# A four-layer attention stack: row extremes and divisions moved to GpSimd, exponentials on the way out of PSUM, more warming products, and new orders on every engine

## The chip, the cores and the metric

One Trainium2 chip, all 8 of its cores, one launch. Every core runs the same program on two of 16 sequences, without exchange between cores. The metric is the device time in microseconds of the slowest core, as the median of the runs. Lower is better.

## The reference

Input x is 16 sequences of 128 tokens by 256 features, with a context of the same size. Eight residual steps follow, each on the layer-normalised x, all in float32. Cut to what matters:

```python
x = x + L0_xattn(ln(x), ctx)      # 16 heads of 16; relu(fc) of both sides; p = softmax(q k / 4)
x = x + L0_ffn(ln(x))             # one of 8 low-rank updates per token
x = x + L1_xattn(ln(x), ctx, seg) # 16 heads over a latent of 64, rope, a window mask
x = x + L1_ffn(ln(x))             # "1f": causal attention of 16 heads of 16, then 8 experts
x = x + L2_xattn(ln(x), ctx)      # one head
x = x + L2_ffn(ln(x))             # one product with binarised weights
x = x + L3_xattn(ln(x), ctx)      # 32 heads of 8, causal and padded
x = x + L3_ffn(ln(x))             # 640 wide, relu squared, ternarised weights
# every attention: softmax(scores + mask, axis=-1) @ v
```

## The kernel before, in words

Each core holds two streams (its two sequences) and all weights in SBUF. Nothing loops over tiles: the work is cut into named jobs such as `('3 s', 0, 1)` (layer 3, scores, stream 0, second pair of groups), and four lists written out by hand, `PE_ORDER`, `DVE_ORDER`, `ACT_ORDER` and `POOL_ORDER`, say in which order TensorE, VectorE, ScalarE and GpSimd do their parts of them. Each engine is in order, so an instruction that waits holds up all that stand behind it in its list. The lists interleave the two streams so that one works while the other waits.

TensorE's results go to two rings of PSUM banks: `score`, two banks of 128x1024 (scores, wide products), and `general`, four of 128x512. The jobs take the banks of a ring in the order of `PE_ORDER`; a job waits in `free_bank` (L1036) until the bank's last user has emptied it. `filled` and `moved` are the waits of the readers for a filled and an emptied bank.

A step `ask` takes mean and variance of x on VectorE (L700 to L705), GpSimd raises the variance to the power -1/2 (L451), and a step `z` normalises on VectorE (L715). `zT` is its transposition through TensorE (L1014) with a copy out on ScalarE (L514).

An attention works by groups of 8 heads (`ATTENTIONS`: two each in layers 0, 1 and 1f, one head in layer 2, four in layer 3, for each stream), each group in two halves of 4 heads (128x512). Before the change:

- `s`: TensorE writes scores of a group to a score bank. In layers 1, 1f, 2 and 3 VectorE runs `rank` (L743), one pass of 128x128 a head, which scales by a negative factor, adds the mask, writes the rows to SBUF (`prob_rows`) and keeps the row's smallest value (`peak`). In layer 0 it only reduces the bank (L732).
- ScalarE takes the exponential of (peak - row), one 128x128 instruction a head, because its bias is one value per row and head (L581).
- In layer 1 VectorE then adds up, inverts and multiplies the rows (`1 p`, L846 to L848). In the other layers a column of ones in the values carries the sum, and VectorE divides at the end (`ao`, L763, L765).
- `t`: TensorE transposes a half (four 128x128 products with the identity, L1014) into a general bank, and it is copied to `probs`, by ScalarE (L598) or, for the second half in layers 1f and 3, by VectorE (L836, `COPIED_BY_VECTOR`).
- `av`: TensorE weighs the values, `ao` turns the narrow result back.

`prep 2` and `prep 3` are VectorE's passes that binarise and ternarise weights (L791 to L794, L802 to L808), `prep sums` the sums they need. `WARM` says how many products of a matrix of ones with itself TensorE does when a job's bank is free and before it waits for the job's operands (L1036); their results are overwritten.

## Time and profile before

| | |
|---|---|
| runs | 218.28, 217.21, 216.46 us; median 217.21 |
| the profiled execution | 215.79 us; span of its slowest core, 4: 214.0 us |
| spans of the cores | 210.2 to 214.0 us |
| busy on core 4 | PE 176.2, PEld 131.3, DVE 137.5, ACT 113.7, POOL 28.8 us |
| chain that ended last | PE 49%, ACT 23%, DVE 13%, issue 9%, POOL 3%, DMA 2% |

PE is TensorE's products, PEld its weight loads (they overlap PE), DVE VectorE, ACT ScalarE, POOL GpSimd. A product in float32 shows as two records, a transposition as one. Busy time is the time in which at least one instruction of the engine ran, so it says nothing of who waits for whom; the waits stand in square brackets in a timeline, with what ended them.

### The profile page before, as it was taken

To read this page: it belongs to the slowest core of one execution; us is meant where nothing else is said; L and a number is where in the kernel's file an instruction comes from. 1 tells how busy PE (TensorE), PEld (TensorE's weight loads), DVE (VectorE), ACT (ScalarE), POOL (GpSimd) and SP (SyncE) were. 2 spreads that over 40 slices of the span, in tenths; PEclk is the share of its full clock that TensorE was granted. 3 is DMA by queue.
4 is the path that set the end of the run, shared out by engine and by line. 5 is a ranking of instruction groups with operands and counts; after the bars stand their busy time and mean duration, and the time that the engine had idled before them with its cause. 6 is when DMAs were issued, how large, how long until landed. Compare 5 with 4: busy or idle time off the path is not lost.

```text
span 214.0 us, 3747 instructions; the slowest of 8 cores (210.2 to 214.0 us)
## 1 busy us (share of the span) xinstructions
PE 176.2 (82%) x1224; PEld 131.3 (61%) x1224; DVE 137.5 (64%) x559; ACT 113.7 (53%) x325; POOL 28.8 (13%) x64
## 2 busy tenths in 40 slices
PE   7766999997899898895775998798967687786884
PEld 7655979664568666483564755655745354464883
DVE  1035255878869998888535686899363877884231
ACT  0442978863356975813868424114342879993130
POOL 3035832120100000101000201110131130001100
PEclk9797699999999999998896799999996999999699
DMA  6989999997000000000000000000000000000001
GB/s 158 249 137 319 224 404 301 349 318 250 13 0 0 3 2 0 0 2 3 0 0 5 0 0 0 0 0 3 0 0 2 0 3 2 5 0 0 3 0 49
DMA packets 5747, 14.98 MB, mean 70 GB/s; under 512 B 2528, under 2 KB 4192, under 8 KB 5216
## 3 DMA queue, kind: packets, MB, share of 16 engines
q1 hardware_dynamic: 5440, 14.33, 23.1%
q10 hardware_dynamic: 288, 0.41, 0.5%
q8 instruction: 10, 0.16, 0.3%
q14 instruction: 9, 0.07, 0.1%
HBM read 14.48 MB, written 0.26 MB: 69 GB/s over the span
## 4 chain that ended last, share of the span: by engine, by line
PE 49%; ACT 23%; DVE 13%; issue 9%; POOL 3%; DMA 2%; DVEq 0%; POOLq 0%; ACTq 0%
ACT prob_rows L581 15%; PE general_psum L1029 9%; PE general_psum L1014 9%; PE score_psum L1029 7%; PE general_psum L1021 5%; PE score_psum L1273 3%; PE score_psum L1021 3%; PE score_psum L1050 2%; POOL rstd L451 2%; ACT probs L598 2%; PE general_psum L1289 2%; DVE prob_rows L743 2%; DMA x_in<-in_x 2%; PE general_psum L1225 1%; ACT narrow_out L514 1%
## 5 line engine op out<-in xcount | busy, mean ns | idle before, releaser
L581 ACT ACTIVATE prob_rows<-prob_rows,peak 128x128 f32<-128x128 f32 x130 | 39.7, 394 | 5.9 <-DVE peak L743 5.9
L1014 PE MATMUL general_psum<-const,prob_rows 128*128 128x128 f32 x194 | 28.6, 288 | 8.3 <-ACT prob_rows L581 7.9
L1014 PEld LDWEIGHTS general_psum<-const,prob_rows 128*128 128x128 f32 x194 | 23.0, 148 | 15.2 <-issue 13.8
L451 POOL TENSOR_TENSOR rstd<-var_eps,minus_half 128x1 f32<-128x1 f32 (+1 forms) x18 | 10.6, 588 | 123.8 <-DVE var_eps L705 121.3
L743 DVE CUSTOM_DVE_ANT_0 prob_rows<-score_psum,mask 128x128 f32<-128x128 f32 x98 | 21.5, 286 | 2.3 <-PE score_psum L1173 1.5
L514 ACT ACTIVATE zT<-general_psum 128x256 f32<-128x256 f32 x20 | 7.7, 383 | 24.4 <-PE general_psum L1014 21.5
L598 ACT ACTIVATE probs<-general_psum 128x512 f32<-128x512 f32 (+1 forms) x30 | 15.6, 572 | 4.2 <-PE general_psum L1014 4.1
L1029 PE MATMUL score_psum<-wm,zT 128*128 128x512 f32 x32 | 14.4, 597 | 0.0
L836 DVE COPY probs<-general_psum 128x512 f32<-128x512 f32 x12 | 8.3, 690 | 7.1 <-PE general_psum L1014 7.0
L514 ACT ACTIVATE big<-general_psum 128x512 f32<-128x512 f32 x16 | 8.8, 593 | 5.5 <-PE general_psum L1014 4.6
L743 DVE DVE_READ_ACCUMULATOR2_ANT peak<- 128x1 f32 x130 | 10.8, 83 | 0.0
L715 DVE TENSOR_SCALAR z<-x,mean_var,rstd 128x256 f32<-128x256 f32 x14 | 6.5, 467 | 5.4 <-POOL rstd L451 5.3
L1014 PE MATMUL general_psum<-const,z 128*128 128x128 f32 x28 | 5.6, 283 | 5.1 <-DVE z L715 5.1
L1029 PEld LDWEIGHTS score_psum<-wm,zT 128*128 128x128 f32 x32 | 5.8, 190 | 6.2 <-issue 6.2
L1225 PE MATMUL general_psum<-probs,values 128*32 128x128 f32 x256 | 9.5, 279 | 0.1
L823 DVE TENSOR_SCALAR big<-general_psum,w,const 128x128 f32<-128x128 f32 x8 | 2.7, 404 | 10.5 <-PE general_psum L1021 10.5
L723 DVE TENSOR_TENSOR x<-x,general_psum 128x256 f32<-128x256 f32 x10 | 4.2, 419 | 7.1 <-PE general_psum L1029 6.3
L581 ACT ACTIVATE prob_rows<-score_psum,peak 128x128 f32<-128x128 f32 x32 | 8.6, 411 | 0.0
L1151 PEld LDWEIGHTS score_psum<-kcT,big 128*128 128x128 f32 x64 | 7.4, 192 | 1.7 <-DVE probs L754 1.1
L743 DVE CUSTOM_DVE_ANT_0 prob_rows<-score_psum,causal 128x128 f32<-128x128 f32 x32 | 7.0, 286 | 2.1 <-PE score_psum L1050 2.1
L1014 PE MATMUL general_psum<-const,big 128*128 128x128 f32 x32 | 5.3, 278 | 3.7 <-DVE big L765 2.1
L1225 PEld LDWEIGHTS general_psum<-probs,values 128*32 128x32 f32 x256 | 7.1, 111 | 2.0 <-issue 1.7
(225 smaller groups left out, 370.7 us busy)
## 6 DMA issues: line engine op xcount, KB each, us to landing
wm<-in_wm SPq DMA_DIRECT2D x1, 3072.0 KB, 29.5
w1o<-in_w1o SPq DMA_DIRECT2D x1, 2560.0 KB, 18.2
w1q<-in_w1q SPq DMA_DIRECT2D x1, 1280.0 KB, 13.7
w3f<-in_w3f SPq DMA_DIRECT2D x1, 1280.0 KB, 17.2
w1f<-in_w1f SPq DMA_DIRECT2D x1, 840.0 KB, 20.6
w<-in_w SPq DMA_DIRECT2D x1, 832.0 KB, 29.3
w<-in_w SPq DMA_DIRECT2D x1, 768.0 KB, 8.3
rows<-in_rows SPq DMA_DIRECT2D x1, 652.0 KB, 10.5
```

The lines of the kernel that those rows point to most:

```text
L451: G.tensor_tensor(rstd[s][:, 0:n], var_eps[s][:, 0:n], minus_half[:, 0:n], ALU.pow).then_inc(power_out[s], 1)
L514: S.activation(out, source(bank), ACT.Copy).then_inc(emptied(*job), 1)
L581: ins = S.activation(rows_p[:, own], source[:, own], ACT.Exp, scale=-1.0, bias=top[:, i:i + 1])
L598: S.activation(probs_of(s, layer, g, a)[:, 0:n], bank[:, 0:n], ACT.Copy)\
L715: V.tensor_scalar(z[s][:, :], source[s][:, :], mean_var[s][:, 0:1], rstd[s][:, 0:1], ALU.subtract, ALU.mult)\
L743: ins = V.tensor_tensor_reduce(out=out[:, own], in0=bank[:, own], in1=mask[:, :], scale=-SCALE[layer], scalar=-3.0 * MASKED, op0=ALU.add, ...
L836: V.tensor_copy(probs_of(s, layer, g, 1), bank[:, :]).then_inc(emptied(*job), 1)
L1014: ins = T.transpose(bank[:, b * P:b * P + P], source[:, b * P:b * P + P], ident)
L1021: ins = T.matmul(bank[:, m * P:m * P + P], w[:, b * cols + m * P:b * cols + m * P + P], actT[:, b * P:b * P + P], start=(b == 0), stop=(b ...
L1029: ins = T.matmul(out, actT[:, b * P:b * P + P], w[:, b * cols + at:b * cols + at + wide], start=(b == 0), stop=(b == n - 1))
L1151: ins = T.matmul(bank[:, i * P:(i + 1) * P], big[s][:, h * P:h * P + P], kcT[s][:, :], start=True, stop=True)
L1225: ins = T.matmul(bank[SLOT * row:SLOT * (row + 1), at * P:(at + 1) * P], values[s][:, v * SLOT:(v + 1) * SLOT], held[:, i * P:i * P + P], ...
```

## The change

The softmax of layers 0, 1f and 3 is cut differently. The extreme is taken off the rows first, by GpSimd in 1f and 3 (half a group, 128x512, an instruction) and by VectorE in layer 0 (a whole group out of PSUM, after the reduction). The rows are transposed as they are, and ScalarE takes the exponential while it moves the transposed half out of PSUM, one 128x512 instruction. VectorE's copies are gone. Layers 1 and 2 keep their exponentials on the rows; in layer 1 GpSimd multiplies by the inverse that VectorE made. `WARM` grows from 9 products ahead of one job to 62 ahead of 25 jobs. All four lists are new. The diff, cut:

```diff
-WARM = {('0 zT', 0): 9}
+WARM = {('0 zT', 0): 12, ('0 ref rows', 0): 3, ('0 v', 0): 1, ('0 k', 1): 1, ('0f zT', 0): 2, ('0f onehot', 1): 2,
+        ('1f rows', 0): 1, ('1f s', 0, 0): 2, ('1f kq', 1): 3, ('1f t', 0, 0, 0): 2, ('1f t', 0, 1, 0): 2,
+        ('1f ao', 0, 0): 1, ('3 v', 0): 1, ('1f t', 1, 1, 0): 1, ('2 s', 0, 0): 3, ('1f m', 1, 1): 3,
+        ('2 av', 0, 0): 3, ('2f zT', 0): 4, ('2 s', 1, 0): 3, ('2 t', 1, 0): 2, ('3 s', 0, 0): 2, ('3 t', 0, 1, 0): 3,
+        ('3f zT', 0): 1, ('3 ao', 1, 1): 1, ('3f h', 1): 3}
...
-COPIED_BY_VECTOR = {("3", 1), ("1f", 1)}
+EXP_ON_ROWS = {"1", "2"}
...
# GpSimd, new
+                elif stage == "s":
+                    g = of[1]
+                    top, job = peak_of(s, layer, g), (name, s, g)
+                    for a in range(2):
+                        if a == 0:
+                            pool.wait_ge(peaks_ready[s], nth(PEAKS, (layer, g)))
+                        else:
+                            moved(pool, *job)
+                        part = heads(rows_of(s, layer, g)[:, a * 512:(a + 1) * 512], 4)
+                        G.tensor_tensor(part, part, spread(top[:, a * 4:a * 4 + 4], P), ALU.subtract).then_inc(rows_lowered[s], 1)
+                elif name == "1 p":
+                    g = of[1]
+                    for a in range(2):
+                        pool.wait_ge(latent_inverse[s], 2 * g + a + 1)
...
+                        G.tensor_tensor(part, part, spread(inverse[s][:, own], P), ALU.mult).then_inc(rows_divided[s], 1)
# ScalarE, stage t
-                        if (layer, a) in COPIED_BY_VECTOR:
-                            continue
...
-                        S.activation(probs_of(s, layer, g, a)[:, 0:n], bank[:, 0:n], ACT.Copy)\
-                            .then_inc(emptied(*job), 1)
+                        if layer in EXP_ON_ROWS:
+                            S.activation(probs_of(s, layer, g, a)[:, 0:n], bank[:, 0:n], ACT.Copy).then_inc(emptied(*job), 1)
+                        else:
+                            S.activation(probs_of(s, layer, g, a)[:, 0:n], bank[:, 0:n], ACT.Exp, scale=-1.0).then_inc(emptied(*job), 1)
# VectorE, rank in layer 0
-                    V.tensor_reduce(top, heads(bank[:, :], GROUP), X_AXIS, ALU.min).then_inc(peaks_ready[s], 1)
+                    now(V.tensor_reduce(top, heads(bank[:, :], GROUP), X_AXIS, ALU.min))
+                    V.tensor_tensor(heads(out, GROUP), heads(bank[:, :], GROUP), spread(top, P), ALU.subtract).then_inc(emptied(*job), 1)
# VectorE, stage t: the copy, gone
-                    V.tensor_copy(probs_of(s, layer, g, 1), bank[:, :]).then_inc(emptied(*job), 1)
# VectorE, 1 p
-                        now(V.reciprocal(inverse[s][:, own], sums[s][:, own]))
-                        V.tensor_tensor(part, part, spread(inverse[s][:, own], P), ALU.mult).then_inc(rows_divided[s], 1)
+                        V.reciprocal(inverse[s][:, own], sums[s][:, own]).then_inc(latent_inverse[s], 1)
# TensorE, stage t
-                            elif (layer, a) == ("0", 1):
+                            elif layer == "0":
                                 moved(pe, "0 s", s, g)
...
+                                pe.wait_ge(rows_lowered[s], nth(LOWERED, (layer, g, a)))
```

Of the lists, the places that the prediction speaks of:

```diff
# PE_ORDER
-    ('0 zT', 0), ('0 sup', 0), ('0 ref', 0), ('0 k', 0), ('0 ref rows', 0), ('0 q', 0), ('0 sup', 1), ('0 zT', 1),
-    ('0 s', 0), ('0 ref', 1), ('0 q', 1), ('0 k', 1), ('0 v', 0), ('0 t', 0, 0), ('0 t', 0, 1), ('0 s', 1),
+    ('0 zT', 0), ('0 ref', 0), ('0 sup', 0), ('0 ref rows', 0), ('0 k', 0), ('0 q', 0), ('0 sup', 1), ('0 s', 0),
+    ('0 zT', 1), ('0 v', 0), ('0 ref', 1), ('0 v', 1), ('0 k', 1), ('0 q', 1), ('prep kr',), ('0 s', 1), ('0 t', 0, 0),
...
-    ('2 t', 0, 0), ('2 av', 0, 0), ('1f moe', 1), ('2f zT', 0), ('3 k', 1), ('2f out', 0), ('2 zT', 1), ('2 s', 1, 0),
-    ('2 t', 1, 0), ('3 zT', 0), ('2 av', 1, 0), ('3 q', 0), ('3 s', 0, 0), ('2f zT', 1), ('2f out', 1), ('3 t', 0, 0),
+    ('2 t', 0, 0), ('2 av', 0, 0), ('1f moe', 1), ('2f zT', 0), ('2f out', 0), ('2 zT', 1), ('2 s', 1, 0),
+    ('2 t', 1, 0), ('3 zT', 0), ('2 av', 1, 0), ('3 q', 0), ('3 s', 0, 0), ('2f zT', 1), ('3 k', 1), ('2f out', 1),
# DVE_ORDER
-    ('1 s', 1, 1), ('1 p', 1, 0), ('1 p', 1, 1), ('1f ask', 0), ('masks', 1), ('1f z', 0), ('prep 3', 0),
+    ('1 q', 1, 1), ('1 s', 0, 0), ('1 s', 0, 1), ('1 p', 0, 0), ('1 p', 0, 1), ('prep 2',), ('1 s', 1, 0),
+    ('1 s', 1, 1), ('1 p', 1, 0), ('prep sums',), ('1 p', 1, 1), ('masks', 1), ('1f ask', 0), ('1f z', 0),
...
-    ('1f gate', 0, 0), ('1f res', 1), ('1f gate', 0, 1), ('1f h ask', 1), ('1f h', 1), ('prep 3', 1), ('1f router', 1),
+    ('1f s', 1, 0), ('1f s', 1, 1), ('1f ao', 0, 0), ('prep 3', 1), ('1f res', 0), ('1f ao', 1, 0), ('1f h ask', 0),
# POOL_ORDER
-    ('0 ask', 0), ('0 z', 0), ('0 ref rows', 0), ('0 ask', 1), ('prep sel',), ('masks', 1), ('masks', 0), ('0f ask', 0),
+    ('0 ask', 0), ('0 ask', 1), ('0 z', 0), ('0 ref rows', 0), ('prep sel',), ('masks', 0), ('0f ask', 0), ('0 z', 1),
...
+    ('2f z', 0), ('2 ask', 1), ('3 ask', 0), ('2f ask', 1), ('2f z', 1), ('3 s', 0, 0), ('3 s', 0, 1), ('3 ask', 1),
+    ('3 z', 0), ('3 s', 0, 2), ('3 s', 0, 3), ('3 s', 1, 0), ('3 s', 1, 1), ('3 s', 1, 2), ('3 s', 1, 3), ('3 z', 1),
```

## Rows read from the trace of the kernel before

**Rows 1.** The cores: span and mean granted TensorE clock.
```profile
core 4: 214.0 us, clock 0.936
...
core 7: 210.2 us, clock 0.976
```

**Rows 2.** Windows of core 4: stage, busy us of each engine (instructions), clock, DMA.
```profile
16.50:31.00 14.50, 13.01 (x117) 11.19 (x118) 6.14 (x9) 9.23 (x30) 9.38 (x22) 0.76 1.07 314
...
99.00:115.00 16.00, 10.50 (x96) 7.82 (x93) 10.30 (x74) 11.65 (x38) 0.00 (x0) 0.85 0.01 2
...
165.00:197.00 32.00, 24.85 (x264) 16.15 (x264) 24.19 (x154) 26.10 (x80) 3.50 (x6) 1.00 0.01 2
```

**Rows 3.** Timeline of ScalarE in layer 3: start us, us, what.
```profile
184.09 2.45 ACT L581 ACTIVATE prob_rows<-prob_rows,peak 128x128 f32<-128x128 f32 x8
...
186.43 1.07 ACT L598 ACTIVATE probs<-general_psum 128x512 f32<-128x512 f32 x2
...
187.38 1.28 ACT L581 ACTIVATE prob_rows<-prob_rows,peak 128x128 f32<-128x128 f32 x4
```

**Rows 4.** ScalarE by line and shape: busy us, mean ns of one.
```profile
L581 ACT ACTIVATE prob_rows<-prob_rows,peak 128x128 f32<-128x128 f32 x130 | 39.7, 394 | 5.9 <-DVE peak L743 5.9
...
L598 ACT ACTIVATE probs<-general_psum 128x512 f32<-128x512 f32 x28 | 15.1, 593 | 3.6 <-PE general_psum L1014 3.6
...
L657 ACT ACTIVATE prob_rows<-score_psum 128x512 f32<-128x512 f32 x4 | 2.4, 596 | 6.9 <-PE score_psum L1029 6.9
```

**Rows 5.** VectorE by line and shape.
```profile
L836 DVE COPY probs<-general_psum 128x512 f32<-128x512 f32 x12 | 8.3, 690 | 7.1 <-PE general_psum L1014 7.0
...
L848 DVE TENSOR_TENSOR prob_rows<-prob_rows,inverse 128x512 f32<-128x512 f32 x8 | 5.5, 692 | 0.3
...
L732 DVE TENSOR_REDUCE peak<-score_psum 128x8 f32<-128x1024 f32 x4 | 4.7, 1219 | 4.0 <-PE score_psum L1050 4.0
...
L752 DVE TENSOR_TENSOR prob_rows<-score_psum,const 128x512 f32<-128x512 f32 x4 | 2.8, 692 | 2.1 <-ACT prob_rows L620 2.0
...
L793 DVE SCALAR_TENSOR_TENSOR w1q<-w1q,ternary,w3f 128x1280 f32<-128x1280 f32 x2 | 3.1, 1552 | 0.1
```

**Rows 6.** GpSimd by line and shape.
```profile
L501 POOL TENSOR_TENSOR x<-x,rows 128x256 f32<-128x256 f32 x4 | 2.9, 724 | 1.1 <-DVE z L715 1.1
...
L487 POOL TENSOR_TENSOR mask<-above,below 128x128 f32<-128x128 f32 x2 | 0.9, 454 | 0.0
...
L482 POOL TENSOR_SCALAR above<-const,seg_f 128x128 f32<-128x128 f32 x2 | 1.5, 732 | 0.2
```

**Rows 7.** GpSimd beside VectorE: two timeline rows, then durations min/median/max by line.
```profile
157.25 0.73 POOL L501 TENSOR_TENSOR x<-x,rows 128x256 f32<-128x256 f32 x1
...
157.32 0.80 DVE L715 TENSOR_SCALAR z<-x,mean_var,rstd 128x256 f32<-128x256 f32 x1 [0.67 <-POOL rstd L451]
...
L715 DVE TENSOR_SCALAR z<-x,mean_var,rstd x14: 404/412/805, 34.1 to 202.2; 128x256 f32<-128x256 f32 x14
...
L743 DVE CUSTOM_DVE_ANT_0 prob_rows<-score_psum,mask x98: 281/285/292, 65.4 to 190.0; 128x128 f32<-128x128 f32 x98
```

**Rows 8.** Timeline of the start: GpSimd, then TensorE.
```profile
14.26 0.72 POOL L474 TENSOR_TENSOR x_in<-x_in,rows 128x256 f32<-128x256 f32 x1 [8.64 <-DMA rows<-in_rows]
...
17.23 1.21 PE L1050 MATMUL score_psum<-big,zT 32*128 32x256 f32 x16
```

**Rows 9.** Timeline of TensorE: warming, and equal work at two clocks.
```profile
1.02 3.94 PE L1036 MATMUL general_psum<-ones 128*128 128x128 f32 x18 [1.02 <-POOL ones L437]
...
13.00 1.06 PE L1021 MATMUL general_psum<-cxT,w 128*128 128x128 f32 x8
...
18.37 2.08 PE L1021 MATMUL general_psum<-zT,w 128*128 128x128 f32 x8
...
159.24 0.68 PE L1162 MATMUL score_psum<-cxT,zT 128*128 128x128 f32 x4 [0.57 <-ACT zT L514]
...
200.01 3.59 PE L1021 MATMUL score_psum<-zT,w3f 128*128 128x128 f32 x20
```

More of the change, by code:

```diff
@@ L85 @@
 PE_ORDER = [
[4 rows of a table removed]
-    ('0f onehot', 0), ('prep kr',), ('0f mod', 0), ('prep out', 0), ('0f zT', 1), ('prep sums',), ('0f sel', 1),
[16 rows of a table removed]
[22 rows of a table added]
 ]
 DVE_ORDER = [
[16 rows of a table removed]
-    ('store', 0), ('store', 1),
[15 rows of a table added]
 ]
 ACT_ORDER = [
[20 rows of a table removed]
[17 rows of a table added]
 ]
 POOL_ORDER = [
-    ('0 ask', 0), ('0 z', 0), ('0 ref rows', 0), ('0 ask', 1), ('prep sel',), ('masks', 1), ('masks', 0), ('0f ask', 0),
[4 rows of a table removed]
[7 rows of a table added]
 ]
@@ L199 @@
 HALVES = [(layer, g, a) for layer, g in ATTENTIONS for a in range(1 if layer == "2" else 2)]
-PEAKS = [(layer, g) for layer, g in ATTENTIONS if layer != "2"]
-RISEN = [(layer, g, a) for layer, g, a in HALVES if layer != "1" and (layer, a) != ("0", 1)]
-COPIED_BY_VECTOR = {("3", 1), ("1f", 1)}
+EXP_ON_ROWS = {"1", "2"}
+PEAKS = [(layer, g) for layer, g in ATTENTIONS if layer not in ("0", "2")]
+RISEN = [(layer, g, a) for layer, g, a in HALVES if layer in EXP_ON_ROWS and layer != "1"]
+LOWERED = [(layer, g, a) for layer, g, a in HALVES if layer not in EXP_ON_ROWS and layer != "0"]
 SCALE = {"0": HD0 ** -0.5, "1": float((HD1 + ROPE) ** -0.5), "1f": (2 * RD) ** -0.5, "2": WIDTH ** -0.5, "3": HD3 ** -0.5}
@@ L303, in program @@
         keys_copied, keys_ready = sem_each("keys_copied"), sem_each("keys_ready")
-        peaks_ready, rows_risen = sem_each("peaks_ready"), sem_each("rows_risen")
+        peaks_ready, rows_risen, rows_lowered = (sem_each(n) for n in ("peaks_ready", "rows_risen", "rows_lowered"))
         latent_risen, rows_divided = sem_each("latent_risen"), sem_each("rows_divided")
+        latent_inverse = sem_each("latent_inverse")
         relu_done, relu_squared, masks_ready = sem_each("relu_done"), sem_each("relu_squared"), sem_each("masks_ready")
@@ L454, in _ @@
                 s = of[0] if of else None
+                layer, _, stage = name.partition(" ")
                 if name.endswith(" ask"):
@@ L492, in _ @@
                     G.tensor_tensor(x_in[s][:, :], x_in[s][:, :], z[s][:, :], ALU.add).then_inc(x_biased[s], 1)
+                elif stage == "s":
[12 more added lines that the diff above has]
+                        pool.wait_ge(latent_inverse[s], 2 * g + a + 1)
+                        part = heads(rows_of(s, "1", g)[:, a * 512:(a + 1) * 512], 4)
+                        own = slice(g * GROUP + a * 4, g * GROUP + a * 4 + 4)
+                        G.tensor_tensor(part, part, spread(inverse[s][:, own], P), ALU.mult).then_inc(rows_divided[s], 1)
                 elif name == "1f res":
@@ L575, in _ @@
                             act.wait_ge(peaks_ready[s], nth(PEAKS, (layer, g)))
-                        elif layer != "0":
+                        else:
                             moved(act, *job)
-                        source = bank_of(job) if layer == "0" else rows_p
                         for i in range(a * 4, a * 4 + (1 if layer == "2" else 4)):
                             own = slice(i * P, (i + 1) * P)
-                            ins = S.activation(rows_p[:, own], source[:, own], ACT.Exp, scale=-1.0, bias=top[:, i:i + 1])
-                        if layer == "0" and a == 1:
-                            ins.then_inc(emptied(*job), 1)
-                        elif layer == "1":
+                            ins = S.activation(rows_p[:, own], rows_p[:, own], ACT.Exp, scale=-1.0, bias=top[:, i:i + 1])
+                        if layer == "1":
                             ins.then_inc(latent_risen[s], 1)
@@ L830, in _ @@
                     rank(s, layer, of[1])
-                elif stage == "t":
-                    g = of[1]
-                    job = (name, s, g, 1)
-                    weighed_before(vec, s, layer, g, 1)
-                    bank = filled(vec, *job)
-                    V.tensor_copy(probs_of(s, layer, g, 1), bank[:, :]).then_inc(emptied(*job), 1)
                 elif stage == "ao" and layer in ("0", "1f"):
```

4 lines of the change are left out of this document (3 added, 1 removed), and 105 rows, old and new, of tables (ACT_ORDER, DVE_ORDER, PE_ORDER, POOL_ORDER).

## The prediction

> **What bounds the kernel now.** The page came first (the shares stand in the table above): TensorE is busy 176.2 us of 214.0, so it idles 37.8. The cores next: the one with mean granted clock 0.976 needs 210.2 us, the one with 0.936 needs 214.0 us, at the same work [rows 1]. So the clock has a price: 3.8 us for 0.040, and some 6 us from 0.936 to 1 by the same slope. The windows by stage show that no engine is the bound everywhere [rows 2]. From 165 to 197 us (layer 3's attention) ScalarE is busy 26.1 of 32 us, TensorE 24.9, VectorE 24.2, GpSimd 3.5. From 99 to 115 us (the attention of layer 1's feed-forward, "1f") TensorE has 5.5 us free while ScalarE is busy 11.7. From 16.5 to 31 us the clock is 0.76. The timeline of layer 3 shows why ScalarE sets the pace there: eight exponentials of 128x128 in 2.45 us, then two 128x512 copies in 1.07 us, then the next eight, with no gap, one group every 3.29 us (184.09 to 187.38) [rows 3]. Layer 3 has 8 such groups, 26.3 us.
>
> **Part 1: layers 1f and 3, exponentials off the rows.** Removed: 96 of the 130 exponentials of 128x128 from SBUF (0.394 us each, one every 0.306 us as 2.45/8) [rows 3, 4], and 12 copies of 128x512 on VectorE at 0.690 us, 8.3 us in all [rows 5]. Added: 24 subtractions of 128x512 on GpSimd, 12 more 128x512 passes on ScalarE. An exponential on the way out of PSUM costs what a copy costs: the Tanh of 128x512 out of PSUM took 0.596, the copy 0.593 us [rows 4]. The GpSimd subtraction is in no row. From 128x128 (0.454) and 128x256 (0.724) the slope is 2.10 ns a column [rows 6], so 128x512 is 0.724 + 256 x 0.0021 = 1.26 us. Bounds: 1.0 us below (a third less slope past 256 columns), and above 2.9 us, four times the 0.732 us that a 128x128 tensor_scalar with a per-row scalar took [rows 6]. I take 1.26, because the operation is the same tensor_tensor as in the nearest two rows; back to back I count 1.24.
>
> Layer 3, per group: GpSimd 2 x 1.24 = 2.48 us, ScalarE 2 x 0.53 and half a narrow copy 0.3, about 1.4, VectorE (24.2 - 5.5)/8 = 2.3 once its 8 copies are gone. TensorE has 24.9 us in the window; by its pieces a group is some 2.5 us, and a third-layer key product (1.0 us) moves in. GpSimd and TensorE therefore become the pair that sets the pace at 2.5 to 2.6 us against 3.29. GpSimd's 8 groups are 19.8, its asks and bias adds 1.8: 21.6 us against the 26.3 of ScalarE. That is 4.7 us; TensorE's own load (24.9 of work, the moved product, the warming) eats some of it. I take -3.5 us, bounds -4.7 and 0.
>
> 1f: the first half group leaves GpSimd 1.3 us after its ranking, while before the exponentials waited behind stream 1's copies on ScalarE. Of the 5.5 us that TensorE has free [rows 2] I take 3 back. Against it, `prep 3` of the second matrix (four passes over 128x1280, 5.5 us of VectorE, two of them at 1.55 [rows 5]) now stands ahead of `1f res`, which TensorE waits for next; about 1.5 of it is late. -1.5 us, bounds -4 and +2.
>
> **Part 2: layer 0.** Removed: 32 exponentials out of PSUM, some 0.4 each, off ScalarE. Added on VectorE: four 128x1024 subtractions out of PSUM. The reduction over the same bank takes 1.219 us and a two-operand 128x512 pass out of PSUM 0.692 [rows 5]; I take 1.25 each, 5.0 us, between 1.22 and 1.38 (twice 0.692). VectorE was busy 6.1 of 14.5 us there [rows 2], so it fits. The score bank is free after these 2.5 us instead of after ScalarE's exponentials. What this gives is TensorE's remaining idle time up to 66 us, about 3 us by stage; I take -1.5, bounds -3 and +1.
>
> **Part 3: the start.** GpSimd stood on the bias rows until 14.26 us and had the power of stream 1 queued behind two adds, so its norm came late, and TensorE, which has `0 zT` of stream 1 ahead of `0 s` of stream 0, got to the scores at 17.23 us [rows 8]. Both orders change: the power goes ahead of the add, the scores ahead of the transposition. TensorE's own chain (the `ref` product of 2.0 us first, then `sup`, three warming products, `k`, `q`, `sup` of stream 1) reaches the scores near 16.0. -1.2 us, bounds -2.5 and +0.5.
>
> **Part 4: layer 1's division.** Eight 128x512 multiplications, 0.692 us each on VectorE [rows 5], become 1.26 on GpSimd, as above. The last half comes 0.6 later, the next update on VectorE 1.4 earlier. VectorE takes `prep 2` in the same stretch. 0 us, bounds -1.5 and +2.
>
> **Part 5: warming.** Nine extra products become 62. One is two records of 128 columns: at the low clock 18 records took 3.94 us, 0.44 per product; at the high one 8 records take 1.06, 0.22 with the neighbours' overlap [rows 9]. 53 more are 11.7 us of TensorE. Those ahead of a wait are free up to its length: behind the `1f`, `2` and `3` names the waits that the trace shows run from 0.52 to 1.30 us, as the 0.57 ahead of the scores of layer 2 [rows 9], 6.8 us in sum over ten places, against 5.1 us of warming there. Of the other 30 (6.6 us) I let half be paid: +3.3 us, bounds 0 and +7.
>
> What they can give back is read from stretches at the low level (1.2 GHz): eight records took 2.08 us at 18.37 and 1.06 at 13.00, both ahead of small waits; 20 records 3.59 at 200.01, the last such stretch [rows 9]. TensorE had waited before them (2.83 us before 17.2). There are eleven such stretches on the path of core 4, from 18.37 to 200.01, and together they lose some 9.5 us; the slope over the cores says 6 [rows 1]. I take back 4.5 us, bounds 0 and 9.
>
> **Part 6: VectorE beside GpSimd.** A z of 128x256 takes 0.41 us alone and took 0.80 while a GpSimd add ran [rows 7]. GpSimd will now be busy some 40 us more. Three or four z's and two-input passes meet it: +0.5 us, bounds 0 and +5. The Trainium skill (SBUF — State Buffer, Who interferes with whom) says that the port pair these two share is locked for a whole instruction, whichever began first, and that VectorE needs it for an instruction with two SBUF inputs. The row of z agrees for one direction. No row shows GpSimd held up.
>
> **The sum.** -3.5 - 1.5 - 1.5 - 1.2 + 0 + 3.3 - 4.5 + 0.5 = -8.4 us. From the profiled execution's 215.8 us that is 207.4. The median of the runs shown is 217.2, 1.4 more, so 208.8; I say 208.5 us.
>
> **The rivals.** (A) The forecast, between 204 and 212 us: 0.60.
> (B) More: the idle time of TensorE (37.8 us of 214) and the lost clock come back together. With layer 3 at -4.7, 1f at -4, layer 0 at -3, the start at -2.5, the clock at -6 and warming at +3.3: -16.9, 200.3 us. For it: ScalarE's queue was in every stage's way. Against: from 31 to 99 us TensorE is near full already. 0.17.
> (C) It hardly moves: GpSimd is held up by VectorE. In 1f `prep 3` runs while the last group is lowered; if GpSimd waits for each of the passes, 5.5 us come onto the path there, and 1 to 2 more through layers 1 and 3. -8.4 + 7 = -1.4, 215.8 us. For it: [rows 7]. Against: the 98 ranking passes, with one input in PSUM, never took over 0.292 us [rows 7], though one ran beside a GpSimd add at 166.3. This is the skill's rule named above taken in the direction that no row shows. 0.14.
> (D) Slower: the subtraction is as slow as GpSimd's dearest 128x128 row [rows 6], 2.9 us for 512 columns. Then layer 3's 16 take 46 us against 26. Gain and loss cancel where 24 x (t - 1.26) = 8.4, at t = 1.6 us, and from there on it is slower; at 1.8 us it is 217.2 - 8.4 + 13 = 221.8, at 2.9 it is 217.2 - 8.4 + 39.4 = 248 us. For it: the broadcast operand is in no 128x512 row. Against: two adjacent sizes of the same operation lie on a line. 0.09, with the case that warming is put ahead of no wait at all.
> The Trainium skill (GPSIMD Engine Reference, Engine selection) speaks against this choice: for two-input elementwise work it names VectorE and puts GpSimd at about half its speed. The rows have 1.8 times at 128x512 (1.26 worked out, against 0.692). By that rule the 16 passes of layer 3 stay on VectorE, 11 us more on an engine with 24.2 - 5.5 in the window, which would then be busy 29.7 of 32 us and gain nothing there, 212.3 us in all. No rival of its own: the change does not do this.
>
> **How the numbers follow.** A measurement of this kernel tells about 1% (2.2 us) from no change. Faster by over 1%: A and B and a sixth of C, 0.80. Within 1%: most of C, 0.11. Slower: D, 0.09. The range from 201.5 to 215.0 leaves out B's far end and D.
>
> **What would show it.** Right: layer 3 from its first score product to its last value product in 26 to 27.5 us, not 30.4; GpSimd the engine with fewest gaps there, 128x512 passes at 1.2 to 1.3 us; ScalarE busy down from 113.7 to about 70; TensorE busy up by some 3 to 8 us although the work is the same; mean clock 0.97 or more; first scores at 16 us. Wrong: GpSimd passes of 1.7 us or more, TensorE waiting for lowered rows for over 1 us a half group, or warming records followed by no wait.

## The result and the profile after

The changed kernel is faster. Against the kernel before, on the same chip, the ratio of the times is 0.930, 95% interval 0.921 to 0.939. Before took a median of 216.84 us. Two runs of the changed kernel took 202.55 and 201.30 us, some 15 us less. In the three other executions (213.09 us, which is the profiled one, 213.66 and 214.43) some of the cores (2 to 5 in the profile) ran at a granted clock near 0.87, so the comparison leaves those runs out and the rows below are of core 1, one of the four that kept theirs. The forecast was 208.5 us, a gain of 8.4 by its sum; the measured gain was nearly twice that.

First the cores, the span and the mean granted clock of each, to be held against [rows 1]:

```profile
core 1: 197.1 us, clock 0.981
...
core 3: 211.3 us, clock 0.870
...
core 7: 199.8 us, clock 0.973
```

The windows of core 1 for the attention of 1f, the experts and the attention of layer 3. The columns are those of [rows 2]:

```profile
91.30:117.40 26.10, 20.62 (x201) 17.26 (x201) 17.67 (x83) 9.88 (x25) 9.96 (x11) 0.95 0.00 1
117.40:146.00 28.60, 28.40 (x124) 18.95 (x125) 17.47 (x69) 7.94 (x20) 2.95 (x5) 0.99 0.00 1
154.00:179.80 25.80, 23.60 (x273) 17.08 (x273) 19.16 (x147) 13.34 (x27) 19.90 (x22) 1.00 0.01 2
```

In layer 3 ScalarE was busy 26.1 of 32 us before [rows 2] and is busy 13.3 of 25.8 now. TensorE has taken its place with 23.6, and GpSimd, at 19.9, is not far behind. The experts are 28.4 us of TensorE in 28.6, so no wait is left there. Of the three stretches the 1f attention is the one with room, 5.5 us in 26.1.

The new and the shrunken groups of instructions, by line and shape (ScalarE, GpSimd, VectorE; busy us, mean ns of one, idle time ahead of them):

```profile
L620 ACT ACTIVATE probs<-general_psum 128x512 f32<-128x512 f32 x32 | 17.3, 598 | 10.2 <-PE general_psum L1029 10.0
L604 ACT ACTIVATE prob_rows<-prob_rows,peak 128x128 f32<-128x128 f32 x34 | 10.6, 391 | 4.2 <-DVE peak L765 4.2
...
L508 POOL TENSOR_TENSOR prob_rows<-prob_rows,peak 128x512 f32<-128x512 f32 x24 | 24.2, 1040 | 10.9 <-DVE peak L765 10.6
...
L516 POOL TENSOR_TENSOR prob_rows<-prob_rows,inverse 128x512 f32<-128x512 f32 x8 | 8.4, 1061 | 22.0 <-DVE inverse L863 21.7
...
L754 DVE TENSOR_TENSOR prob_rows<-score_psum,peak 128x1024 f32<-128x1024 f32 x4 | 4.9, 1224 | 0.1
```

An exponential of 128x512 on the way out of PSUM took 598 ns; the plain copy took 593 [rows 4]. The exponentials of 128x128 are 34 where there were 130. GpSimd's subtraction took 1.04 us, at the low end of what the prediction allowed (1.0 to 2.9, taken as 1.26). VectorE's 128x1024 subtraction took 1.22 us, the low end of what was worked out (1.22 to 1.38, taken as 1.25).

The timeline of layer 3 shows the new pace, GpSimd first, then TensorE:

```profile
162.63 4.04 POOL L508 TENSOR_TENSOR prob_rows<-prob_rows,peak 128x512 f32<-128x512 f32 x4 [1.07 <-DVE peak L765]
167.65 4.03 POOL L508 TENSOR_TENSOR prob_rows<-prob_rows,peak 128x512 f32<-128x512 f32 x4 [0.99 <-DVE peak L765]
...
166.55 1.97 PE L1029 MATMUL general_psum<-const,prob_rows 128*128 128x128 f32 x16
168.44 1.40 PE L1242 MATMUL general_psum<-probs,values 128*32 128x128 f32 x32
170.21 1.14 PE L1188 MATMUL score_psum<-big,zT 32*128 32x512 f32 x8 [0.36 <-DVE peak L765]
```

GpSimd lowers four halves (two groups) in 4.03 us and then waits 1 us for VectorE. TensorE transposes four halves in one stretch (16 transpositions) and waits for almost nothing. Before it did a half at a time (4) and waited for exponentials ahead of most of them, as in this row of TensorE's timeline on core 7 of the kernel before:

```profile
167.48 0.63 PE L1014 MATMUL general_psum<-const,prob_rows 128*128 128x128 f32 x4 [0.54 <-ACT prob_rows L581]
```

So ScalarE did hold it up, and no new engine does: TensorE is now the bound itself, with GpSimd close behind, as a run further down shows.

To see where the 15 us are, the table cuts the time at the starts of six products of TensorE (at each cut the median over the cores, for the changed kernel over cores 0, 1, 6 and 7; a column is the difference of two cuts). Columns: to the first scores of layer 0 | layer 0 and its feed-forward, to layer 1's first query product | layer 1, to the start of its first output products | to the first scores of 1f | 1f whole, to its last expert product | layers 2 and 3, to the last value product | to the end | sum. The rows of the experiments, used further down, carry the names of their runs.

```
before                18.0  34.1  29.9  16.4  56.0  40.1  18.3   212.8
changed               16.4  31.4  28.3  16.0  54.7  33.8  17.3   197.9
e1_no_warm            16.8  31.4  28.3  16.0  55.3  34.2  17.3   199.3
e2_warm_before        18.3  33.7  29.2  16.3  58.0  38.9  17.2   211.6
e3_old_orders         17.9  35.3  29.2  16.0  53.7  33.8  17.2   203.1
e4_lower_on_vector    16.7  31.4  28.3  16.0  58.2  40.4  17.8   208.8
e5_prep3_split        16.7  31.6  28.3  16.0  52.3  33.8  17.3   196.0
e6_layer0_old         16.3  39.3  28.3  16.0  56.2  33.8  17.4   207.3
e7_divide_on_vector   16.9  31.4  29.7  17.9  54.5  33.9  17.2   201.6
e8_extra_passes       17.3  32.2  28.3  16.0  56.4  37.6  18.2   206.0
e9_warm_double        17.0  31.9  28.3  16.0  56.5  36.0  18.1   203.8
e10_old_start         20.0  32.0  28.3  16.0  54.7  33.8  17.3   202.1
e11_layer0_old_early  17.1  40.6  28.3  16.0  54.1  33.8  17.3   207.2
```

Layers 2 and 3 give 6.3 us (4.6 of them in layer 3's attention, 30.4 to 25.8), layer 0 2.7, layer 1 2.0, the start 1.6, 1f 1.3, the end 1.0. One caution for such a table: the new orders also move small products across its cuts, as `1 kv` and `prep sums` from layer 0's column into layer 1's, so columns compare exactly only between kernels with the same order of TensorE. Within 1f this was so large (the attention 22.8 to 25.8, the experts 33.2 to 28.9, mostly because `1f o`, `1f out` and `3 v` of stream 1 now stand ahead of the first expert product) that only the sum is shown. In the row `before` a column also holds what its cores lost at the lower clock: layer 0 took 33.1 to 33.2 us on five of them and 35.1 on three, while the cores of the changed kernel agree within 0.1.

### The profile page after: what moved, and what is told of

Read it like the earlier page. It is cut to its first block, busy times and chain, and to the rows that moved or that the text cites. A ratio compares the mean times of both kernels' runs of the same rounds, so it can differ in the third digit from the quotient of the medians.

```text
span 211.3 us, 3839 instructions; the slowest of 8 cores (197.1 to 211.3 us)
## 1 busy us (share of the span) xinstructions
PE 192.6 (91%) x1330; PEld 150.1 (71%) x1330; DVE 131.7 (62%) x543; ACT 85.5 (40%) x209; POOL 62.5 (30%) x96
## 3 DMA queue, kind: packets, MB, share of 16 engines
q1 hardware_dynamic: 5440, 14.33, 22.8%
## 4 chain that ended last, share of the span: by engine, by line
PE 66%; DVE 18%; ACT 7%; DMA 3%; issue 3%; POOL 1%; SPq 0%; DVEq 0%; ACTq 0%
PE general_psum L1029 13%; PE general_psum L1044 10%; PE score_psum L1044 9%; PE general_psum L1036 6%; PE general_psum L1306 4%; ACT prob_rows L604 4%; DMA w<-in_w 3%; PE general_psum L1051 3%; PE score_psum L1290 3%; PE general_psum L1242 3%; PE score_psum L1036 3%; PE score_psum L1188 3%; DVE prob_rows L765 2%; PE score_psum L1065 2%; DVE peak L753 2%
## 5 line engine op out<-in xcount | busy, mean ns | idle before, releaser
L508 POOL TENSOR_TENSOR prob_rows<-prob_rows,peak 128x512 f32<-128x512 f32 x24 | 24.2, 1040 | 14.2 <-DVE peak L765 14.0
L620 ACT ACTIVATE probs<-general_psum 128x512 f32<-128x512 f32 x32 | 17.6, 598 | 12.2 <-PE general_psum L1029 12.1
L1051 PE MATMUL general_psum<-ones 128*128 128x128 f32 x96 | 18.5, 341 | 1.0 <-POOL ones L441 1.0
L1044 PE MATMUL score_psum<-wm,zT 128*128 128x512 f32 x32 | 18.3, 724 | 0.0
L1051 PEld LDWEIGHTS general_psum<-ones 128*128 128x128 f32 x96 | 16.8, 252 | 1.7 <-POOL ones L441 1.0
L516 POOL TENSOR_TENSOR prob_rows<-prob_rows,inverse 128x512 f32<-128x512 f32 x8 | 8.4, 1062 | 22.0 <-DVE inverse L863 21.7
L1044 PEld LDWEIGHTS score_psum<-wm,zT 128*128 128x128 f32 x32 | 7.2, 233 | 7.7 <-issue 7.7
L604 ACT ACTIVATE prob_rows<-prob_rows,peak 128x128 f32<-128x128 f32 x34 | 10.6, 391 | 4.3 <-DVE peak L765 4.3
L1242 PE MATMUL general_psum<-probs,values 128*32 128x128 f32 x256 | 10.5, 301 | 0.0
L1306 PE MATMUL general_psum<-w_out,big 128*128 128x256 f32 x32 | 8.1, 410 | 1.3 <-ACT big L538 1.3
## 6 DMA issues: line engine op xcount, KB each, us to landing
wm<-in_wm SPq DMA_DIRECT2D x1, 3072.0 KB, 28.4
w1o<-in_w1o SPq DMA_DIRECT2D x1, 2560.0 KB, 17.9
w<-in_w SPq DMA_DIRECT2D x1, 832.0 KB, 28.4
```

Of the source, the lines that this page charges most:

```text
L508: G.tensor_tensor(part, part, spread(top[:, a * 4:a * 4 + 4], P), ALU.subtract).then_inc(rows_lowered[s], 1)
L604: ins = S.activation(rows_p[:, own], rows_p[:, own], ACT.Exp, scale=-1.0, bias=top[:, i:i + 1])
L620: S.activation(probs_of(s, layer, g, a)[:, 0:n], bank[:, 0:n], ACT.Exp, scale=-1.0).then_inc(emptied(*job), 1)
L1044: ins = T.matmul(out, actT[:, b * P:b * P + P], w[:, b * cols + at:b * cols + at + wide], start=(b == 0), stop=(b == n - 1))
L1051: T.matmul(bank[:, 0:P], ones[:, :], ones[:, :], start=True, stop=True)
L1242: ins = T.matmul(bank[SLOT * row:SLOT * (row + 1), at * P:(at + 1) * P], values[s][:, v * SLOT:(v + 1) * SLOT], held[:, i * P:i * P + P], ...
```

## The experiments

The theory was that of the prediction: ScalarE's exponentials set the pace of layer 3, and each part of the change gives its own small sum. The rivals were that the warming and the clock had brought the unforeseen half, that the orders had, and that GpSimd is the new bound. All ratios are against the kernel before on the same chip.

**The warming, taken out of the changed kernel and put into the old one.**

```diff
# e1_no_warm: the changed kernel
-WARM = {('0 zT', 0): 12, ('0 ref rows', 0): 3, ('0 v', 0): 1, ...}
+WARM = {('0 zT', 0): 9}
# e2_warm_before: the kernel before, the other way round
```

> The changed kernel with the old warming (9 products ahead of the first job instead of 62 ahead of 25). Theory P (pace: the gain is ScalarE freed of exponentials, and warming pays for itself only just, as the sum had it with +3.3 for its cost and -4.5 for the clock): 203 to 204 us, ratio 0.935 to 0.945. Theory C (clock: warming gives back most of the lost clock at next to no cost): 207 to 209 us, ratio 0.955 to 0.965, with a mean granted clock of 0.93 to 0.95 in place of 0.974 to 0.983. If warming costs more than it gives: under 201.5 us.

> The kernel before with the new warming alone. Theory P: 215 to 217 us, ratio 0.99 to 1.00, since the products stand ahead of other waits than in the new orders. Theory C: 211 to 213 us, ratio 0.97 to 0.985, mean clock up from 0.955 to 0.975. In both TensorE is busy some 10 us more.

Without it the changed kernel takes 0.939 (0.928 to 0.950) of before, 205.9 us; with it the old one takes 0.989 (0.981 to 0.997). So it is worth 1.9 and 2.4 us. The first alone could not be told from nothing; the second can. Its net value is what the prediction had, 1.2 us, or a little more, and it does not explain the missing half. The granted clock rose without it too, to 0.949 to 0.983 over the cores from 0.936 to 0.976 before. In the old kernel the stages show both sides of it: 1f pays 2.0 us for the products (56.0 to 58.0), layers 2 and 3 gain 1.2 and the end 1.1, where TensorE had come out of waits at the lower level.

**The new operations in the orders of before.**

```diff
# e3_old_orders: PE_ORDER as before; in the other lists only what the new operations need
-# VectorE: the '1f t' and '3 t' copies; ScalarE: the '0 s', '1f s' and '3 s' exponentials
+# GpSimd: '1 p' ahead of ('1f ask', 0), '1f s' ahead of ('1f res', 0), '3 s' ahead of ('3 ask', 1) and ('3f ask', 0)
```

> The changed operations and the new warming in the orders of before (the moved exponentials, copies and GpSimd steps put where their data comes). Theory P: 204 to 207 us, ratio 0.94 to 0.955, since ScalarE is freed all the same. Theory O (orders: the operations need the new orders to give anything, above all the start and the attention of layers 0 and 1f): 209 to 213 us, ratio 0.965 to 0.985.

0.951 (0.942 to 0.961). The operations and the warming without the orders give 10.5 us, the orders 4.6 more. By the columns (TensorE's order is that of before, so they compare exactly) layers 2 and 3 have all their gain here, 40.1 to 33.8, and 1f gains 2.3, 56.0 to 53.7, which is more than the changed kernel has. Layer 0 becomes slower, 35.3 against 34.1, or against 33.7 in the run with the same orders and the same warming. Its new subtraction gives nothing where it is put into the old order, and the trace has the place. VectorE does both subtractions of stream 1 (1.22 and 1.23 us) before it normalises stream 0 for the feed-forward, and TensorE, which does not wait for that in the old kernel with the warming, now waits 1.45 us:

```profile
36.74 0.44 PE L1270 MATMUL general_psum<-const,z 128*128 128x128 f32 x2 [1.45 <-DVE z L977]
```

The fair comparison for the operations alone is this run with the old kernel that has the warming: 0.989 to 0.951 and 211.6 to 203.1 us, so they are worth some 8 us in the old orders, of which 5.1 in layers 2 and 3 and 4.3 in 1f, less the 1.6 in layer 0. What the new orders add is 3.9 us in layer 0, 1.5 at the start and 0.9 in layer 1, and they lose 1.0 in 1f.

**Layer 0 alone, as before, in the new orders.**

```diff
# e6_layer0_old, layer 0 only
-now(V.tensor_reduce(top, heads(bank[:, :], GROUP), X_AXIS, ALU.min))
-V.tensor_tensor(heads(out, GROUP), heads(bank[:, :], GROUP), spread(top, P), ALU.subtract).then_inc(emptied(*job), 1)
+V.tensor_reduce(top, heads(bank[:, :], GROUP), X_AXIS, ALU.min).then_inc(peaks_ready[s], 1)
# ScalarE: eight exponentials a group out of PSUM again, ('0 s', 0, 0) behind ('0 ref', 1), ('0 s', 0, 1) behind
# ('0 q', 1), ('0 s', 1, x) behind ('0 av', 0, 0); a plain copy after the transposition
# e11_layer0_old_early: both ('0 s', 0, x) behind ('0 ref', 1), both ('0 s', 1, x) behind ('0 t', 0, 1)
```

> The changed kernel with layer 0's softmax as before: VectorE only reduces, ScalarE takes the exponentials out of PSUM (32 of 128x128) and copies the transposed halves. By my sum's term for layer 0 (-1.5 us) the stretch from the first scores to the first query product grows from 31.4 to 33 us, ratio 0.935 to 0.94. Rival N: VectorE's 5 us and ScalarE's 13 us trade even, because TensorE is 29.2 of 31.4 us busy there: 31 to 32 us, ratio 0.927 to 0.933.

0.971 (0.967 to 0.976): the stage takes 39.3 us instead of 31.4. The place of ScalarE's steps was my choice here, so a second placement was run:

> The changed kernel with layer 0's softmax of before, as in the run before that undid it, but ScalarE takes the exponentials of stream 0 both ahead of query product 1 and those of stream 1 right behind stream 0's transposed halves, as early as its own order allows. Where the 7.9 us that layer 0 lost in that run (31.4 to 39.3 us from the first scores to layer 1's first query product) are the operation's worth in the new orders, this stays at 38 us or more and 208 us in all or more, since TensorE still waits for the bank. Where my placing of ScalarE's steps made most of it, the stage falls to 34 to 36 us and the whole to 204.5 to 206.5 us: then the operation is worth 3 to 4 us and not 8.

0.975 (0.966 to 0.984), and the stage is 40.6 us. The two timelines of TensorE, with the row of ScalarE for the second, show that each placement has its own wait:

```profile
26.31 2.02 PE L1180 MATMUL score_psum<-big,zT 32*128 32x256 f32 x16 [2.18 <-ACT prob_rows L718]
```

```profile
26.16 1.16 PE L1151 MATMUL general_psum<-tA,w 128*128 128x128 f32 x8 [3.19 <-ACT values L651]
...
21.61 4.23 ACT L718 ACTIVATE prob_rows<-score_psum,peak 128x128 f32<-128x128 f32 x16
```

Put late, the exponentials hold the score bank, and the scores of stream 1 wait 2.18 us for it. Put early, they are 4.23 us in one piece, and the values queue behind them: TensorE waits 3.19 us. These two waits are not the whole. In the first run TensorE also waits 1.13 us ahead of the product that waits 3.19 in the second, and 1.85, 0.40 and 0.80 ahead of later transpositions, and behind the 2.18 it runs at the lower level for a while: the scores take 2.02 us for 1.15 and the transpositions 2.71 for 1.97. So the new order of TensorE wants the bank early and ScalarE free, which the new operation gives. The same operation costs 1.6 us in the old orders (33.7 to 35.3, with the same warming) and is worth 7.9 to 9.2 in the new ones, as measured against these two placements of the old one. The new orders without it are slower than the old: layers 0 and 1 take 67.6 or 68.9 us against 64.0. Order and operation are no sum of two terms. A third placement might do better than these two; that wasn't tried.

**The subtractions of 1f and layer 3 on VectorE.**

```diff
# e4_lower_on_vector
-POOL_ORDER: ('1f s', s, g), ('3 s', s, g)
+# VectorE, at the end of rank(), the same two passes a group
+V.tensor_tensor(part, part, spread(top[:, a * 4:a * 4 + 4], P), ALU.subtract).then_inc(rows_lowered[s], 1)
```

> The changed kernel with the 24 subtractions of 128x512 in layers 1f and 3 on VectorE (0.69 us each, behind the ranking) in place of GpSimd (1.04 us). Theory P: VectorE, 18 of 25.8 us busy in layer 3, gets 11 us more there and becomes the bound at 29 us: layer 3 takes 28 to 30 us instead of 25.8 and the whole 205 to 208 us, ratio 0.945 to 0.96. Rival R (VectorE has the room, and the shorter pass and one hand-over less make up for it): 201 to 203 us, ratio 0.925 to 0.935.

0.973 (0.966 to 0.980), slower than the 0.945 to 0.96 that I had expected. Layers 2 and 3 take 40.4 us, as long as before the change (layer 3 alone some 32), and 1f 58.2 instead of 54.7. The window of layer 3 says why. VectorE is busy 28.4 of 31.7 us:

```profile
157.80:189.50 31.70, 25.00 (x273) 17.86 (x273) 28.43 (x162) 13.43 (x27) 3.45 (x6) 0.95 0.01 2
```

So all of layer 3's gain hangs on which engine takes the subtraction. The prediction had priced just this case, at 29.7 of 32 us busy and 212.3 us in all; 0.973 of its 217.2 is 211.3. The Trainium skill (GPSIMD Engine Reference, Engine selection) sends two-input elementwise work to VectorE because GpSimd is about half as fast at it. At 128x512 the gap measured here is smaller (1.04 against 0.69 us, 1.5 times), and following the rule costs 4% (0.973 against 0.930), because the fast engine was the full one.

**More passes on GpSimd, and its price by size.**

```diff
# e8_extra_passes: a pass more for each group of layer 3, on data that nobody reads, and eight probes behind ('1f h ask', 1)
+G.tensor_tensor(heads(w1o[:, (4 * s + g) * 512:(4 * s + g + 1) * 512], 4), heads(W3["q"][:, 0:512], 4), spread(C["ident"][:, 0:4], P), ALU.subtract)
```

> The changed kernel with one more GpSimd pass of 128x512 for each of layer 3's 8 groups, into an unused place (the output is the same), and eight passes of four forms measured alone in GpSimd's long idle time of the expert stage. Theory G (GpSimd sets the pace of layer 3, as forecast): layer 3 grows by nearly all of 8 x 1.04, from 25.8 to 32 to 34 us, ratio 0.957 to 0.97. Rival T (TensorE, 23.6 of 25.8 us busy, sets it and GpSimd's 19.9 have slack): it grows by 2 to 4.5 us, ratio 0.94 to 0.95. Forms: if a stride-0 second operand is what made 1.04 out of the 1.26 us worked out, the plain 128x512 pass takes 1.2 to 1.3 us and the spread one 1.04, and at 128x256 0.72 against 0.6; if the line was bent instead, both 128x512 forms take 1.04.

0.961 (0.954 to 0.968). Eight passes of 1.04 are 8.3 us, and layer 3 grew by 3.8, from 25.8 to 29.6. More than half of what was added was slack: GpSimd was second, TensorE first. With the passes GpSimd works without a gap from 164.85 to 183.49 us and TensorE waits 0.28 to 0.37 us for its halves, so here GpSimd is the bound, and that shows how near it was. The other columns of this run grew by 4.3 us together (0.9 in the start, 0.8 in layer 0, 1.7 in 1f with the probes, 0.9 at the end); no run parts the probes in this from the lower clock of some of its cores (0.959 to 0.992). The probes were run to see why 1.26 was wrong. Timeline of GpSimd, 128x256 and 128x512, plain and with the broadcast operand:

```profile
117.05 0.73 POOL L566 TENSOR_TENSOR w1o<-w 128x256 f32<-128x256 f32 x1
117.86 0.68 POOL L567 TENSOR_TENSOR w1o<-w,const 128x256 f32<-128x256 f32 x1
118.61 1.04 POOL L568 TENSOR_TENSOR w1o<-w 128x512 f32<-128x512 f32 x1
119.73 1.04 POOL L569 TENSOR_TENSOR w1o<-w,const 128x512 f32<-128x512 f32 x1
```

The broadcast operand costs nothing. The line through 128 and 256 columns (2.1 ns a column) is bent: from 256 to 512 it is 1.2 ns.

**The second ternarising step, out of the way.**

```diff
# e5_prep3_split, DVE_ORDER
-    ('1f ao', 0, 0), ('prep 3', 1), ('1f res', 0),
+    ('1f ao', 0, 0), ('1f res', 0),
...
+    ('1f gate', 0, 0), ('prep 3', 1, 0), ('prep 3', 1, 1), ('1f gate', 0, 1),
...
+    ('2 z', 0), ('prep 3', 1, 2), ('1f gate', 1, 1), ('2 s', 0, 0), ('prep 3', 1, 3), ('2 av', 0, 0),
```

> The changed kernel with the second ternarising step (four VectorE passes, 6.4 us at a stretch with the first one held up behind a GpSimd pass) taken from between `1f ao` and `1f res` and put one or two passes at a time into places where VectorE waits in the expert stage. Theory S (this step stands on the path and is why the 1f attention takes 25.8 us now against 22.8 before): the stretch from 1f's first scores to the first expert product falls to 23 to 24.5 us, the expert stage stays at 28.9 or grows by under 0.7, the whole is 1 to 2 us shorter, ratio 0.920 to 0.926. Rival: TensorE is full in the expert stage and only gets there earlier to wait there: ratio 0.928 to 0.932, the same sum over the two stages.

That 1f is slower in the new orders than in the old has its place in the trace of the changed kernel. VectorE's timeline, the four passes between the attention's output and the residual, then TensorE's wait for what comes after them:

```profile
105.32 0.42 DVE L787 TENSOR_TENSOR big<-general_psum,inverse 128x256 f32<-128x256 f32 x1
105.66 1.72 DVE L813 TENSOR_SCALAR w1q<-w3f,ternary 128x1280 f32<-128x1280 f32 x1
107.41 1.55 DVE L814 SCALAR_TENSOR_TENSOR w1q<-w3f,ternary,w1q 128x1280 f32<-128x1280 f32 x1
109.00 1.55 DVE L815 SCALAR_TENSOR_TENSOR w1q<-w1q,ternary,w3f 128x1280 f32<-128x1280 f32 x1
110.58 1.49 DVE L816 TENSOR_TENSOR w3f<-w3f,w1q 128x1280 f32<-128x1280 f32 x1
112.11 0.42 DVE L949 TENSOR_TENSOR tA<-z,general_psum 128x256 f32<-128x256 f32 x1
...
113.30 0.41 PE L1029 MATMUL general_psum<-const,big 128*128 128x128 f32 x2 [2.10 <-DVE big L787]
...
117.40 1.84 PE L1044 MATMUL score_psum<-wm,zT 128*128 128x512 f32 x3
```

The first pass takes 1.72 us there, beside a GpSimd subtraction, and 0.88 in the run with the passes spread over waits of VectorE further on. The wait is then 0.90 us and the first expert product starts 2.6 us earlier:

```profile
112.09 0.41 PE L1130 MATMUL general_psum<-const,big 128*128 128x128 f32 x2 [0.90 <-DVE big L883]
...
114.78 3.68 PE L1145 MATMUL score_psum<-wm,zT 128*128 128x512 f32 x8
```

0.917 (0.912 to 0.922), a median of 200.1 us over its six runs, and 1f takes 52.3 us instead of 54.7 with every other column within 0.3. This version is the fastest of the study: against before by 8%, against the changed kernel by some 2 us in its profile (196 against 198), where the intervals of the two ratios just touch.

**Layer 1's division back on VectorE.**

```diff
# e7_divide_on_vector
-V.reciprocal(inverse[s][:, own], sums[s][:, own]).then_inc(latent_inverse[s], 1)
+now(V.reciprocal(inverse[s][:, own], sums[s][:, own]))
+V.tensor_tensor(part, part, spread(inverse[s][:, own], P), ALU.mult).then_inc(rows_divided[s], 1)
```

> The changed kernel with layer 1's eight multiplications on VectorE again (0.69 us each against 1.04). By my sum (0 us) the stretch from the first query product to 1f's first scores stays at 44.3 us within 0.5, ratio 0.928 to 0.934. Rival V: VectorE, 26.2 of 31 us busy there, is the bound and gets 5.5 us more: 46 to 49 us, ratio 0.94 to 0.955.

0.945 (0.941 to 0.950), 3.3 us more than the changed kernel by the ratios. The stages agree: 29.7 instead of 28.3 and 17.9 instead of 16.0, together 3.3. In the old orders the same move is worth at most 0.3: the kernel before with nothing but the warming has 29.2 and 16.3 there, the one with the operations too 29.2 and 16.0. TensorE's rows on core 4 show the waits behind the 3.3 us:

```profile
68.79 0.63 PE L1066 MATMUL general_psum<-const,prob_rows 128*128 128x128 f32 x4 [0.75 <-DVE prob_rows L900]
...
75.70 3.69 PE L1343 MATMUL general_psum<-w_out,big 128*128 128x256 f32 x16 [1.93 <-ACT big L574]
...
81.84 0.66 PE L1066 MATMUL general_psum<-const,prob_rows 128*128 128x128 f32 x4 [1.14 <-DVE x L780]
...
84.19 0.41 PE L1066 MATMUL general_psum<-const,tB 128*128 128x128 f32 x2 [0.69 <-DVE tB L771]
```

In the changed kernel the second is 1.29 us and the others are not there, so the waits grew by 3.2 us. The last two wait for the update of x and its norm, which stand on VectorE behind the divisions of stream 1.

**Twice the warming.**

```diff
# e9_warm_double: every entry of WARM but the first twice as large, 50 products more
```

> The changed kernel with twice the warming at 24 of its 25 places (the first stays at 12), 50 products more, 11 us of TensorE at 0.22. It measures what warming costs where the waits are used up already. Theory F (the waits are full after the first 50, and half of those cost something, as my term of +3.3 us had it): nearly all of it is paid, 6 to 10 us longer, ratio 0.958 to 0.977, and the mean clock does not rise beyond 0.98. Rival: the waits still hold more: 0 to 4 us longer, ratio 0.93 to 0.95.

0.948 (0.936 to 0.961), 3.9 us slower by the ratios and 5.9 by the profiles, less than the 6 to 10 that I had expected. Fifty products are some 11 us of TensorE at the high level, so about half to two thirds of them fell into waits that were longer than the first dose. The mean granted clock stayed at 0.98 to 1.00, so the second dose had little left to buy. Its price shows in layers 2 and 3, 36.0 us against 33.8, and in 1f, 56.5 against 54.7.

**The start, in its old order.**

```diff
# e10_old_start: POOL_ORDER ('0 ask', 1) behind ('0 ref rows', 0); PE_ORDER ('0 zT', 1) ahead of ('0 s', 0)
```

> The changed kernel with the start as before in two lists: GpSimd's power for stream 1 behind the two adds that wait for the bias rows, and stream 1's transposition ahead of stream 0's scores on TensorE. By my term for the start (-1.2 us) the first scores come at 17.5 to 18 us instead of 16.4 and the whole is 1 to 1.5 us longer, ratio 0.934 to 0.938. Rival: VectorE and TensorE only meet later anyway (`0 k` of stream 1 and the subtraction set the second scores): under 0.5 us, ratio 0.928 to 0.933.

Three of its four runs took 205.8 to 206.9 us (the fourth 218.3) beside 218.4 for before, 0.943, for which no interval was given; the first scores come at 20.0 us and not at 16.4. The first row below is the changed kernel's:

```profile
15.61 1.15 PE L1065 MATMUL score_psum<-big,zT 32*128 32x256 f32 x16
```

The old start within the new lists is 2 us worse than the start of before itself (18.0). In its trace GpSimd's second add waits 1.24 to 2.85 us on six of the eight cores for ScalarE to copy out the reference rows (0.08 on six of them before), and the power of stream 1 stands behind that add. So the 3.6 us of this run are not the change's gain; that is 18.0 to 16.4.

## Why the prediction was right in direction and short in size

**What bounded the kernel** was read rightly. ScalarE held up layer 3, and with its exponentials gone TensorE hardly waits there. Of the marks named for "right", layer 3's length (25.8, just better than 26 to 27.5), the scores' start and the clock of 0.97 and more came. Three did not: the GpSimd pass took 1.04 and not 1.2 to 1.3 us, TensorE and not GpSimd is the engine with the fewest gaps, and ScalarE is busy 85.2 us where 70 was named. TensorE's busy time rose by 3.6 us, inside the 3 to 8 named, if core 1 (175.4) is held against core 7 of before at nearly the same clock (171.8). The 70 followed from no sum: 113.7 less 96 exponentials at their spacing of 0.306 and with 12 passes of 0.53 more is 91, from which layer 0's go.

**Part 1, layer 3**: -3.5 forecast, -4.6 measured, at the bound of 4.7. The term was mis-sized by the GpSimd pass. At 1.04 us a group costs GpSimd 2.1 and not 2.5 us, TensorE alone sets the pace, and the `3 k` product and the warming had room. **1f**: -1.5 forecast, -1.3 measured, and its reason holds: the operation gives 4.3 in the old orders (58.0 to 53.7, with the same warming; 3 forecast), and the place of `prep 3` costs 2.4 of what the new ones would give (1.5 forecast).

**Part 2, layer 0**: -1.5 forecast, -2.7 measured, inside its bounds, for a reason that the step did not have. It priced the operation as if its value did not depend on the order, and the runs show that this one loses 1.6 us in one set of orders and gains 7.9 in the other.

**Part 3, the start**: -1.2 forecast, -1.6 measured; first scores forecast at 16.0, measured at 16.4, on core 1 at 15.6.

**Part 4, layer 1's division**: 0 forecast, 3.3 us by the run that undid it, beyond the bound of 1.5; in place layer 1 gained 2.0, of which 0.7 comes with the warming alone (29.9 to 29.2). This step failed, in the same way as that of layer 0. I weighed 0.6 us later for the last half against an update 1.4 us earlier, in the order of before, where it indeed comes out at nothing. In the new orders VectorE has `prep 2` and `prep sums` between its rankings, and eight passes more (5.5 us [rows 5]) make it late: TensorE waits 0.75 us for the last half of stream 0, 0.64 more ahead of the output product, and 1.14 and 0.69 for the update of x and its norm.

**Part 5, the warming**: -1.2 net forecast, -1.9 and -2.4 measured. The difference was about right. Its two terms, +3.3 and -4.5, were not measured by themselves, so both may be off by the same amount.

**Part 6, contention**: +0.5 forecast, 1.5 us found. The two z's of 0.81 are beside GpSimd adds, as two were before the change [rows 7], so they cost nothing new. New are the first pass of `prep 3` for the second matrix, 1.72 us where it takes 0.88, and one 128x256 pass of `prep 2`, 1.01 where its neighbour takes 0.34. The first was on the path. Durations min/median/max by line, VectorE, GpSimd twice, VectorE, and VectorE's same pass in the run without GpSimd's subtractions, where it takes 0.88 both times:

```profile
L736 DVE TENSOR_SCALAR z<-x,mean_var,rstd x14: 401/412/810, 32.0 to 186.1; 128x256 f32<-128x256 f32 x14
...
L508 POOL TENSOR_TENSOR prob_rows<-prob_rows,peak x24: 1039/1040/1042, 93.5 to 176.7; 128x512 f32<-128x512 f32 x24
...
L516 POOL TENSOR_TENSOR prob_rows<-prob_rows,inverse x8: 1038/1040/1214, 64.4 to 78.6; 128x512 f32<-128x512 f32 x8
...
L813 DVE TENSOR_SCALAR w1q<-w3f,ternary x2: 877/1296/1715, 82.0 to 105.7; 128x1280 f32<-128x1280 f32 x2
...
L849 DVE TENSOR_SCALAR w1q<-w3f,ternary x2: 876/878/880, 82.9 to 110.2; 128x1280 f32<-128x1280 f32 x2
```

GpSimd's 24 subtractions never took over 1.042 us, and of its eight multiplications one took 1.21, so rival C is out: VectorE was held up, GpSimd hardly. The pass of `prep 2` likewise takes 0.35 where GpSimd has no multiplications. These instructions are all tensor_scalar with one input in SBUF. The prediction had quoted the rule on two inputs for z; the sentence that fits is another of the same section of the Trainium skill (SBUF — State Buffer, Who interferes with whom): copies and tensor_scalar contend too, when they run in a mode that takes both ports. The trace agrees: 0.41 to 0.81, 0.34 to 1.01 and 0.88 to 1.72 us. Which mode they ran in no row shows. Rival D is out by the 1.04. The measured time, some 202 us, lies below the 204 to 212 of A. Rival B (200.3 us at 0.17) came nearest in size, with layer 3 and layer 0 close to its terms, but the start, the clock and 1f gave less than it had, and layer 1, which it left at 0, gave 2.0.

**The sum.** The step that failed for the whole is that the orders were given a gain only at the start (-1.2) and a cost only at `prep 3`, and every operation was priced in the orders of before. The orders are worth 4.6 us, nearly all in layer 0 and at the start. The operations with the warming are worth 10.5 where the other terms of the forecast come to 7.2: layers 2 and 3 gave 6.3, of which the prediction had 3.5 in layer 3 and some of the warming's 1.2. Which of the single moves in layer 0's order carries its 3.9 us stays open; no run took one of them alone.
